# Each stage normalises its successor's first pair; the last MLP pair stores its up product whole

## The diff under test

Each stage runs its own norm once more: it loads rows of its output's first pair as pair 8, computes their statistics and applies them in `xn`. The next stage skips load, statistics, power and apply of pair 0, and signals in their place. In the sparse MLP pair 6 holds 23 counts of pair 7, as the middle pairs do, and the other nine, `sizes` and `keep` stand between the up sums of pair 7. Those sums go whole to `first_up`, in the space of sT, as for the first pair; eight DVE products of 688 columns multiply them into s, and the turns of h follow behind the up product instead of within it.

```diff
+    def made_before(self, it):
+        return is_first(it) and self.carry.stage > 0
     def load_one(self, sp, it, p):
-        if is_first(it) and self.carry.stage > 0:
-            sp.wait_ge(self.carry.ahead[p], 16 * self.carry.stage)
+        if self.made_before(it):
             sp.nop().then_inc(self.landed[p].full, 16)
             return
         sp.wait_ge(self.landed[p].free, self.landed[p].turn(it))
-        sp.dma_start(self.xn[:, p, :], rows(self.x_in, it, p)).then_inc(self.landed[p].full, 16)
+        source = rows(self.x_out, 0, p) if isinstance(it, int) and it == PAIRS else rows(self.x_in, it, p)
+        sp.dma_start(self.xn[:, p, :], source).then_inc(self.landed[p].full, 16)
     def stats_one(self, v, it, p):
+        if self.made_before(it):
+            v.nop().then_inc(self.var_ready[p], 1)
+            return
     def apply_one(self, v, it, p):
+        if self.made_before(it):
+            v.nop().then_inc(self.ready[p], 1)
+            return
...
# self attention, DVE (the other stages alike)
-                    if not last:
-                        norm.stats_one(v, it + 1, p)
+                    norm.stats_one(v, it + 1, p)
...
-                    if not last:
-                        norm.apply_one(v, it + 1, p)
+                    norm.apply_one(v, it + 1, p)
...
# sparse MLP, DVE
-                    done = 0 if first else COUNTS_BEHIND_FIRST if second else COUNTS_EARLY if left else COUNTS
+                    done = 0 if first else COUNTS_BEHIND_FIRST if second else COUNTS_EARLY
...
+                        if left:
+                            some(1)
                         v.wait_ge(y_added, 4 * j)
+                        if not left:
+                            v.wait_ge(down_read, READS * j)
                         for q in range(STEPS):
-                            gate_step(j + 1, 1 - half, q, next_late)
+                            if left:
+                                gate_step(j + 1, 1 - half, q, next_late)
+                            else:
+                                whole_up_step(j, q, next_late)
...
-                    if first:
-                        for p in range(2):
-                            part = s[:, 2 * half + p, :]
-                            nc.vector.tensor_tensor(part, part, first_up[:, p, 0:I], ALU.mult)
-                        v.drain().then_inc(h_ready, 4 * STEPS)
+                    if first or not left:
+                        for q in range(STEPS):
+                            for p in range(2):
+                                n = slice(2 * q * WIDE, 2 * (q + 1) * WIDE)
+                                part = s[:, 2 * half + p, n]
+                                nc.vector.tensor_tensor(part, part, first_up[:, p, n], ALU.mult)
+                            v.drain().then_inc(h_ready, 4)
...
-                            if not left and q == 0:
-                                threshold()
-                                sizes(half, 0)
-                                keep(half, 0)
-                                sizes(half, 1)
-                                v.wait_ge(y_added, 4 * j)
-                                up_step(j, q, lambda at: keep(half, 1) if at == 0 else None)
...
# sparse MLP, PE
-                    if is_first(j):
+                    if is_first(j) or not left:
                         for n in range(EARLY):
-                            turn_h(j, half, n)
+                            turn_h(j, half, n, True)
```

More of the change, by code:

```diff
@@ L115, in __init__ @@
         self.ident = sb("ident", [P, P])
-        self.ahead = [sem(f"ahead{p}") for p in range(2)]
         self.stored = sem("stored")
         self.stage = 0
-    def load_ahead(self, sp, norm, x_out):
-        for p in range(2):
-            sp.wait_ge(norm.landed[p].free, 16 * (PAIRS + 1))
-            sp.dma_start(self.xn[:, p, :], rows(x_out, 0, p)).then_inc(self.ahead[p], 16)
     def stores_landed(self, sp):
@@ L133, with __init__ @@
 class Norm:
-    def __init__(self, nc, sb, sem, slots, x_in, carry):
-        self.nc, self.x_in, self.carry = nc, x_in, carry
+    def __init__(self, nc, sb, sem, slots, x_in, x_out, carry):
+        self.nc, self.x_in, self.x_out, self.carry = nc, x_in, x_out, carry
         self.xn = carry.xn
@@ L174, in pool @@
         for p in range(2):
+            if self.made_before(it):
+                pool.nop().then_inc(self.rstd_ready[p], 1)
+                continue
             pool.wait_ge(self.var_ready[p], it + 1)
@@ L320, in self_attention @@
         mask16 = sb("mask16", [P, P], BF16)
-        norm = Norm(nc, sb, sem, slots, x_in, carry)
+        norm = Norm(nc, sb, sem, slots, x_in, x_out, carry)
         xr = carry.xr
@@ L403, in step @@
                 def step(b, it, p, last):
-                    if not last:
-                        norm.load_one(sp, it + 1, p)
+                    norm.load_one(sp, it + 1, p)
                     sp.wait_ge(x_tile[p].free, x_tile[p].turn(it))
@@ L413, in _ @@
                 each_batch(sp, step)
-                carry.load_ahead(sp, norm, x_out)
                 store(PAIRS - 1, 1)
@@ L428, in _ @@
                     norm.pool(pool, it + 1)
+                norm.pool(pool, PAIRS)
             @block.vector
@@ L923, in step @@
                 def step(b, it, p, last):
-                    if not last:
-                        pool.wait_ge(norm.var_ready[p], it + 2)
-                        norm_power(nc, norm.st[:, p, :], norm.nhalf[:, :]).then_inc(norm.rstd_ready[p], 1)
+                    pool.wait_ge(norm.var_ready[p], it + 2)
+                    norm_power(nc, norm.st[:, p, :], norm.nhalf[:, :]).then_inc(norm.rstd_ready[p], 1)
                     if isinstance(b, int) and b == 1:
@@ L1019, in step @@
                             add([at((p, name), it, last) for name in ("y0", "y1")], it if p else it - 1, 1 - p)
-                        if not last and i == 2:
+                        if i == 2:
                             norm.stats_one(v, it + 1, p)
-                        if not last and i == 3:
+                        if i == 3:
                             norm.apply_one(v, it + 1, p)
@@ L1411, in body @@
                 def body(j, left):
-                    if left == 2:
+                    if left:
                         norm.load(sp, j + 2)
-                    elif left == 0:
-                        carry.load_ahead(sp, norm, x_out)
                     for p in range(2):
@@ L2064, in body @@
                 def body(j, half, left):
-                    if not is_first(j):
+                    if left and not is_first(j):
                         for q in range(STEPS):
@@ L2196, in up_step, with whole_up_step @@
                     step(j, q, outs, up_first, up_full, up_taken, between)
-                def first_up_step(q, between):
+                def whole_up_step(j, q, between):
                     outs = [first_up[:, p, b * WIDE:(b + 1) * WIDE]
                             for p, b in ((0, 2 * q), (1, 2 * q + 1), (1, 2 * q), (0, 2 * q + 1))]
-                    step(0, q, outs, up_first, up_full, up_taken, between)
+                    step(j, q, outs, up_first, up_full, up_taken, between)
                 def weighed(j, q):
@@ L2254, in body @@
                         for q in range(STEPS):
-                            first_up_step(q, lambda at: some(1))
+                            whole_up_step(0, q, lambda at: some(1))
                     elif second:
@@ L2259, in body @@
                             gate_step(j + 1, 1 - half, q, lambda at: some(1))
-                    elif left:
+                    else:
                         apply = [lambda: sizes(half, 0), lambda: keep(half, 0), lambda: sizes(half, 1), lambda: keep(half, 1)]
-                        late = iter([*range(done + 1, COUNTS), *apply])
+                        late = iter([*range(done + 1 if left else done, COUNTS), *apply])
                         def next_late(at):
@@ L2271, in next_late @@
                                     todo()
-                        some(1)
+                        if left:
+                            some(1)
                         v.wait_ge(y_added, 4 * j)
+                        if not left:
+                            v.wait_ge(down_read, READS * j)
                         for q in range(STEPS):
-                            gate_step(j + 1, 1 - half, q, next_late)
+                            if left:
+                                gate_step(j + 1, 1 - half, q, next_late)
+                            else:
+                                whole_up_step(j, q, next_late)
                         for _ in range(COUNTS):
@@ L2284, in body @@
                             keep(half, p)
-                    if first:
-                        for p in range(2):
-                            part = s[:, 2 * half + p, :]
-                            nc.vector.tensor_tensor(part, part, first_up[:, p, 0:I], ALU.mult)
```

(63 more changed lines are left out.)

## What the kernel has to compute

```python
x = x + _L0_attn_ref(_layernorm(x, axis=-1), ...)    # causal attention, 32 heads
x = x + _L0_xattn_ref(_layernorm(x, axis=-1), ctx, ...)   # window attention
x = x + _L0_ffn_ref(_layernorm(x, axis=-1), ...)     # mixture of low-rank experts
x = x + _L1_attn_ref(_layernorm(x, axis=-1), ...)    # sparse MLP
x = x + _L1_xattn_ref(_layernorm(x, axis=-1), ctx, ctx)   # autocorrelation
x = x + _L1_ffn_ref(_layernorm(x, axis=-1), ...)     # linear with routed low-rank experts

# sparse MLP
s = jax.nn.silu(jnp.einsum('bsh,ih->bsi', x, w_gate))
_, idx = jax.lax.top_k(-jnp.abs(s), k)               # k = I / 2, per row
flat = flat.at[rows, idx.reshape(B * S, k)].set(0.0)
s = s * jnp.einsum('bsh,ih->bsi', x, w_up)
return jnp.einsum('bsi,hi->bsh', s, w_down)
```

## The kernel as it stood

| | us |
|---|---|
| median of 3 runs | 4408.68 |
| lowest, highest | 4403.26, 4409.28 |
| profiled execution, own time | 4406.19 |
| its span | 4404.4 |
| PE busy | 4056.5 (92%) |
| DVE busy | 2880.4 (65%) |
| ACT busy | 1806.2 (41%) |
| POOL busy | 813.1 (18%) |
| mean granted PE clock | 0.962 |

### Its profile

How to read it: one execution, slowest core, us unless ns; L and a number is a source line. 1 busy time by engine, 2 the same in 40 slices (tenths; PEclk the granted TensorE clock), 3 DMA queues, 4 the chain that set the end, 5 groups by cost and what they waited for, 6 DMA issues and landing times. The chain is left out here.

```text
span 4404.4 us, 61337 instructions
## 1 busy us (share of the span) xinstructions
PE 4056.5 (92%) x19554; PEld 2324.7 (53%) x19554; DVE 2880.4 (65%) x6332; ACT 1806.2 (41%) x3555; POOL 813.1 (18%) x633
## 2 busy tenths in 40 slices
PE   8999999799997999899689999999999797899899
PEld 4455554566664555466355556565656353444454
DVE  4555454666665544348888888888898824888432
ACT  3343333355553111036665555556565602333100
POOL 0000000211112455510102130202121121100344
PEclk9999999899998999999789999999999898999999
DMA  3001010232223243488477989898989686444221
GB/s 143 29 29 43 29 35 28 103 109 99 101 96 136 106 160 160 194 296 273 164 272 239 325 286 327 273 321 291 315 292 303 240 276 210 134 140 143 88 96 67
DMA packets 206200, 767.61 MB, mean 174 GB/s; under 512 B 22785, under 2 KB 40578, under 8 KB 203906
## 3 DMA queue, kind: packets, MB, share of 16 engines
q1 hardware_dynamic: 205954, 764.45, 50.7%
HBM read 654.79 MB, written 84.41 MB: 168 GB/s over the span
## 5 line engine op out<-in xcount | busy, mean ns | idle before, releaser
L2464 PE MATMUL g_ps<-g_ring,g_xT 128*128 128x344 f32 x3584 | 1065.5, 459 | 91.1 <-ACT g_u L2353 38.0
L2464 PEld LDWEIGHTS g_ps<-g_ring,g_xT 128*128 128x128 f32 x3584 | 687.2, 193 | 460.8 <-ACT g_u L2353 39.1
L2543 PE MATMUL g_ps<-g_ring,g_sT 128*128 128x512 f32 (+1 forms) x1232 | 533.7, 593 | 3.5 <-ACTq L2379 1.9
L2365 ACT ACTIVATE g_spare_act<-g_high,g_small 128x1504 bf16<-128x1504 uint16 x256 | 394.5, 1542 | 310.5 <-DVE g_small L2123 186.4
L2365 ACT ACTIVATE g_spare_act<-g_low,g_small 128x1504 bf16<-128x1504 uint16 x256 | 394.4, 1543 | 167.9 <-DVE g_small L2123 154.0
L2543 PEld LDWEIGHTS g_ps<-g_ring,g_sT 128*128 128x128 f32 (+1 forms) x1232 | 232.2, 190 | 292.7 <-issue 290.5
L2096 DVE TENSOR_SCALAR_CACHE_REDUCE g_spare<-g_low,g_small 128x1248 uint16<-128x1248 uint16 x256 | 376.5, 1508 | 8.5 <-issue 4.8
L2096 DVE TENSOR_SCALAR_CACHE_REDUCE g_spare<-g_high,g_small 128x1248 uint16<-128x1248 uint16 x256 | 376.3, 1507 | 2.0 <-issue 0.5
L624 PE MATMUL a_ps<-a_wqkv,a_xT 128*128 128x512 f32 x768 | 337.8, 593 | 0.0
L560 ACT ACTIVATE a_probs<-a_ps,a_nmax 128x128 f32<-128x128 f32 x512 | 181.3, 366 | 215.4 <-DVE a_nmax L469 207.3
L2155 DVE TENSOR_TENSOR g_u<-g_u,g_ps 128x344 f32<-128x344 f32 x276 | 138.4, 510 | 161.9 <-PE g_ps L2464 131.8
(11 more groups left out here) (298 smaller groups left out, 6024.9 us busy)
## 6 DMA issues: line engine op xcount, KB each, us to landing
g_ring<-w_sums SPq DMA_DIRECT2D x256, 688.0 KB, 5.0
g_ring<-in_w_gu SPq DMA_DIRECT2D x192, 688.0 KB, 5.2
g_ring<-w_down_sums SPq DMA_DIRECT2D x160, 512.0 KB, 4.6
g_ring<-in_w_down SPq DMA_DIRECT2D x120, 512.0 KB, 4.5
x<-k_xr SPq DMA_DIRECT2D x80, 512.0 KB, 2.9
k_xn<-x SPq DMA_DIRECT2D x80, 512.0 KB, 5.5
k_xr<-x SPq DMA_DIRECT2D x64, 512.0 KB, 6.1
m_blocks<-in_w_gu SPq DMA_DIRECT2D x16, 1376.0 KB, 9.3
```

What stands on the lines that cost most here:

```text
L2365: nc.scalar.activation(spare_act[:, p, :], keys[:, p, DVE_COLS:I], ACT.Sign, scale=-1.0, bias=trial[:, p:p + 1], accum_out=signs[:, p:p + 1])
L2464: last = nc.tensor.matmul(PS[:, bank, 0:WIDE], xT[:, half, a, c, :], ring[:, slot, c * WIDE:(c + 1) * WIDE], start=(c == 0), stop=(c == HC ...
L2543: last = nc.tensor.matmul(PS[:, DOWN_BANK[k], :], sT[0:q, DOWN_PRODUCTS[k][0], c + h, :], ring[0:q, slot, h * BANK:(h + 1) * BANK], start= ...
```

## Expected

The prediction took DVE to bound the sparse MLP's last pair. It summed 22 us there and 9 net at the stage boundaries to 31, shaded to 30, from 4408.7: 4379 us, range 4368 to 4391.

## Timing with the edit

The kernel now needs 1.0% less time.

| | before | after |
|---|---|---|
| median, us | 4408.98 (4 runs) | 4364.34 (4 runs) |
| lowest to highest | 4403.26 to 4413.14 | 4356.44 to 4365.74 |
| span of the profiled execution | 4404.4 | 4362.2 |
| mean granted PE clock | 0.962 | 0.969 |

The ratio is 0.9896, 95% interval 0.9879 to 0.9913: 44.6 us faster.

The account below looks back on a forecast made before the run.

Parts of the forecast that it names:

- the last MLP pair: Last pair of the sparse MLP: down starts near 3570 instead of 3593.1, 22 us won, 3 fewer if sums hold PE up.
- the stage starts: Stage boundaries: first-pair statistics and scaling leave the waits, 4 + 3 + 4 + 2 = 13 us, net 9.
- the part in series: Behind the last keep: eight products with drains 7 us, last turns and copies 3, half clock 2.
- The forecast's own sum for DVE: Last MLP pair: counts 35, sizes and keeps 10, 28 sums 14, 59 us from about 3491; last keep near 3558.
- The 2 us for half clock: Last MLP pair, behind the last turns and copies: a little half clock on PE, 2 us.
- The 4 us said to come back: Stage tails: statistics in DVE's chain of self attention's last batch cost about 2.4 us, other tails 1 to 2.
- The strongest way to the other side: Sums and counts stall each other, half clock lasts tens of us, tails return 13; near 4420 us, slower by over 0.2% 0.02.

## Looking back

### Why the prediction was right on the last MLP pair and short of the gain

The change made the kernel 44.6 us faster in the first measurement (4408.98 to 4364.34) and 34.7 in a second one (4401.06 to 4366.4). The main cause is the last MLP pair, 22 us: its nine late counts and two keeps now run on DVE between the sums of the up product, so PE no longer waits 29.8 us for them. With the MLP's part of the change alone the kernel took 4381.96 us, 23.4 less than the kernel before beside it. Its profile shows no wait at all in the last pair's up product. The forecast was 31 us off 4408.7, 22 for the last pair and 9 for the stage starts, and it fell short in the rest. The table compares the starts of the same instructions in the two profiled executions: each line is what one stretch took after, less what it took before, and the lines add up to the difference of the spans.

| stretch | us |
|---|---|
| self attention, with its longer tail | +2.8 |
| start of window attention | -3.3 |
| window attention | +2.3 |
| start of the mixture | -4.6 |
| mixture | -3.5 |
| start of the MLP | -4.6 |
| MLP, pair 0 | -2.3 |
| MLP to its last output sums | -22.0 |
| start of autocorrelation | -0.8 |
| autocorrelation | -1.4 |
| start of routed linear | -4.1 |
| routed linear | -0.6 |
| sum | -42.2 |

**The last pair, 22 us: right in its path and its total.** The forecast said that DVE could do its late counts and keeps while PE runs the up product without stopping, and that only the products with s, the last turns and a little half clock would stand in series behind. It had up done 66 us behind its start, the last keep 69, down 81. Measured from 3475.61: up ended at 66.4, the last keep at 71.4 and down began at 82.2. The keep was 2.4 us late, and the part in series was 10.7 us and not 12, because the turns started 3.6 us into the 6.99 us of products and did not wait for the last; the two misses nearly cancel. The forecast's own sum for DVE, 59 us from about 3491, would have ended at 3550, and it put the last keep at 3558 without a term for the 8 us between. The 2 us for half clock were there too: the 30 turns took 5.79 us, and at the rate of the same turns within the up product of the kernel before, 8 in 1.04 us, they would take 3.9. The windows of the kernel after show the clock (columns: busy us of PE, weight load, DVE, ACT and POOL, then the granted clock, DMA share, GB/s):

```profile
3475.00:3541.00 66.00, 65.09 (x224) 42.05 (x223) 53.17 (x113) 32.27 (x44) 3.81 (x3) 1.00 0.90 321
3541.00:3550.00 9.00, 0.99 (x4) 0.34 (x2) 8.61 (x9) 0.00 (x0) 0.00 (x0) 0.73 0.26 84
3550.00:3558.00 8.00, 6.00 (x31) 5.54 (x32) 3.88 (x5) 4.68 (x10) 1.58 (x1) 0.67 0.00 0
3558.00:3568.00 10.00, 10.00 (x29) 4.68 (x29) 0.00 (x0) 0.41 (x1) 1.57 (x1) 1.00 0.70 261
```

The clock was 1.00 while PE worked through the up product, 0.73 and 0.67 in the wait and the turns behind it, and 1.00 again in down. With 1.00 and 0.50 as the two levels, that is about 10 us at half clock.

**The stage starts, said 13 us and 4 back, 9 net: mis-sized, and this is the step that failed.** The change takes the first pair's statistics and scaling out of the head of each stage. The starts gave 17.4 us. The forecast took 4 us each for the mixture and routed linear and marked the others down for their loads: MLP 3, window attention 2, autocorrelation 0. In MLP and window attention the loads held nothing back: MLP's start gave 4.6, window attention's 3.3; the mixture gave 4.6 and routed linear 4.1. The last 0.8 us, at autocorrelation's start, are not the change's: a kernel in which autocorrelation normalised its own first pair waited there 10.86 us, the kernel after 10.91. So the change gave 16.6 us there. The 4 us said to come back were 2.4 for self attention and 1 to 2 for the other tails. In self attention's last batch the statistics stand in DVE's chain, as said. PE's timeline before and then after:

```profile
749.08 0.63 PE L646 MATMUL a_ps<-k_ident,a_probs 128*128 128x128 f32 x4 [0.38 <-DVE a_probsT L485]
755.05 3.69 PE L646 MATMUL a_ps<-k_ident,a_probs 128*128 128x128 f32 x16 [5.35 <-DVE a_probs L479]
```

```profile
750.89 0.63 PE L650 MATMUL a_ps<-k_ident,a_probs 128*128 128x128 f32 x4 [2.08 <-DVE a_probsT L491]
757.19 3.69 PE L650 MATMUL a_ps<-k_ident,a_probs 128*128 128x128 f32 x16 [5.67 <-DVE a_probs L485]
```

The waits grew by 1.7 and 0.3 us, 2.0 together, said 2.4, and with the products behind them, 3.09 us against 2.41, 2.7. In window attention's tail no wait grew. In the MLP's there is one: the new 0.88 us in the last pair's up product, which the 22 us already count. So the net of the starts was about 14 and not 9.

**Pair 0 of the MLP, put at nothing.** The diff cuts pair 0's two products of 2752 columns into eight of 688 with a signal behind each two, so the turns start while DVE still multiplies. PE's wait ahead of them fell from 41.1 to 38.3 us, and in the full change with pair 0's products alone put back whole it was 40.8 again. That is 2.3 us of gain which the diff showed and the forecast passed over.

**The rest is not shown to be the change's.** 22.0 + 2.3 + 14 is about 38. That explains a time near 4371 us, which is still inside the forecast's range; the profiles differ by 42.2 and the medians by 44.6, and what carried the result below 4368 is open. The second measurement, 34.7 us (27 to 41), holds 38 and also the forecast's 31. The kernel before ran between 4393.8 and 4418.3 us, and the forecast's starting point, 4408.7 from three runs, was near the highest of its three medians. The stretches of the table that no part of the change explains move by this much between executions. In window attention and the mixture together the profile after is 1.2 us quicker than before; but the kernel with the MLP's part alone, whose code there is that of the kernel before, is 10.9 us slower in them than the kernel before, and the early normalisation alone, whose code there is that of the kernel after, 10.7 us slower than before. Window attention's 2.3 us in the table lie where the granted clock was 0.50 in the profile after, from 1364.0 to 1370.8 us. At the mixture's start the same 32 narrow products took 3.79, 4.84 or 7.09 us by the moment at which the clock rose: in the profile after the granted clock was 0.50 for 3.2 us from the first turn of x and then 1.00, with the early normalisation alone 0.50 for 15.3 us. The Trainium skill, "TensorE: Matmul & The Clock Gate", "What you observe", says that the point of this rise differs from run to run, by 500 ns either way. The traces agree that it differs, but by 12 us here. A theory that the shorter wait brought the clock up sooner was tried: with 15 extra transposes ahead of the turns PE worked again after 10.6 us and not 15.0, much as in the kernel after (10.4), and the products still took 4.85.

**The halves don't add up, and a small part of the reason is shown.** The early normalisation alone gained 7.6 us and the MLP's part 23.4, together 31, against 34.7 and 44.6 for the whole. Alone, the early normalisation puts more work on DVE in pair 6, where DVE's late counts set the end of PE's wait: it grew from 29.8 to 32.8 us. With that part taken out of the MLP stage again it was 29.8. In the full change the last pair has more slack on DVE, but not enough for all of this work: the up product took 64.9 us without a wait in the kernel with the MLP's part alone and 66.4 in the kernel after, with a wait of 0.9 to 1.2 us for DVE in all three profiles that have both parts. So about 1.5 of the 3 us are hidden. Open stays why both kernels with the early normalisation alone, and the one with the MLP's part alone, had the slow start of the mixture (7.09 us) and all three with both parts the quick one (3.79): eight profiles are too few to call it chance or cause. In the whole mixture the two groups lie 8 to 12 us apart, and the kernel before lies between them.

**The strongest way to the other side** was that sums and counts hold each other up. It did not come: in the up product PE waited 0.88 us in all, half clock behind it lasted some 10 us and not tens, and the tails gave back about 4 us and not 13.

### What to carry to other kernels

Where an engine's work is all done before another may start (counts, then keeps, then the products), look for a place to keep the waiting engine's output, here a buffer free until the next step, so that both run at once and only a cheap join stays in series: here 7 us of products, and 22 us won of a wait of 30. Work moved from the head of a stage into the tail of the one before gains its full length only where the tail has slack on that engine; in the MLP it cost 3 us where DVE set the end, and about 1.5 with the late counts spread out. And read every branch that a diff's condition covers: `first or not left` changed two pairs, not one.

### What the runs showed of the hardware

The product of pair 0 on DVE took 3022 ns for 2752 f32 columns in the kernel before and 872 for 688 in the kernel after: (3022 - 872) / 2064 is 1.04 ns a column, with some 155 ns for each instruction. Cutting two into eight cost 6.6 against 6.0 us busy and gave 2.3 us back by the earlier start of the turns. The Trainium skill, "VectorE: DVE Perf Modes", section "The TRN2 errata", gives (N + 151) / 0.96 ns for an f32 `tensor_tensor` add. By that formula an estimate for these multiplies is 874 and 3024 ns, and the rows agree within 2 ns.

The time at which PE's clock rises behind a barrier moved a stage by up to 11.6 us between executions of the same code (the mixture from its first turn to its last sum: 3.5 us under the kernel before in the profile after, 8.1 over it with the early normalisation alone). A gain of a few us in such a stage can't be credited to a change from one profile of each.
